# A decoder layer on one core: passage reordered, x2 of the later batches turned by way of DRAM and VectorE

### What is the reference?

```python
def reference(x, ctx, ...):           # x (4, 512, 512), ctx (4, 512, 256), float32
    x1 = layernorm(x + lightning_attn_with_gate(x) @ Wo)          # 16 heads of 32
    query, key = ctx @ xWq.T + bq, ctx @ xWk.T + bk
    attention = softmax(query @ key.T)                            # (4, 512, 512)
    x2 = layernorm(x1 + x1 @ attention.T)                         # 'bln,bmn->blm'
    gate = silu((x2 @ q8(gate_w)) * gate_scale)                   # 512 -> 1536
    up = (x2 @ q8(up_w)) * up_scale
    return layernorm(x2 + ((gate * up) @ q8(down_w)) * down_scale)
```

### What does the change do?

The list of the passage moves the last two attention turns and the third output product's first part ahead of the last head group's output turn, and splits the first xm stage into its TensorE part (`xm_ps`, early) and the rest (`xm_x2`). The x1 turns of later batches move one stage ahead. For batches 1 to 3 x2 is written to DRAM in 32x32 blocks, four writes a tile, read back as one transfer a tile, turned in place in 32x32 blocks by VectorE, and split from there by ScalarE and VectorE.

```diff
-XP_LATER = 18
+XP_LATER = 14
...
+    x2_dram = nc.dram_tensor("x2_scratch", (C, K, J, HD, J, HD), F32, kind="Internal").ap()
+    x2_rows = x2_dram.rearrange("t k q s r e -> t r s (k q) e")
+    x2_cols = x2_dram.rearrange("t k q s r e -> t (q s) k (r e)")
...
-                    ("X", "at", 0, 1), ("turned_back", b, g), ("ot_hi", b, g), ("ot_lo", b, g), ("X", "at", 2, 3), ("prep", b, 6),
-                    ("out", b, 0), ("X", "squares", 0), ("stats", b, 0), ("prep", b, 7), ("X", "xm", 0), ("prep", b, 8),
+                    ("X", "at", 0, 1), ("X", "at", 2, 3), ("out_part", b, 2), ("X", "xm_ps", 0),
+                    ("turned_back", b, g), ("ot_hi", b, g), ("ot_lo", b, g), ("prep", b, 6),
+                    ("out", b, 0), ("X", "squares", 0), ("X", "xm_x2", 0), ("stats", b, 0), ("prep", b, 7), ("prep", b, 8),
...
-            X_STAGES = [[], [("ctx_turn",)], [("ctx",)], [("qk",)], [("en", 0, 1), ("soft", 0, 1), ("x1_turn", 0)],
-                        [("x1_turn", 1), ("x1t", 0)], [("en", 2, 3), ("soft", 2, 3), ("x1_turn", 2), ("x1t", 1)],
-                        [("at", 0, 1), ("x1_turn", 3), ("x1t", 2)], [("at", 2, 3), ("x1t", 3)],
-                        [("xm", 0)], [("xm", 1)], [("xm", 2), ("xm", 3)], [("x2t", 0, 1)], [("x2t", 2, 3)], [], []]
+            X_STAGES = [[], [("ctx_turn",)], [("ctx",)], [("qk",), ("x1_turn", 0)],
+                        [("en", 0, 1), ("soft", 0, 1), ("x1_turn", 1), ("x1t", 0)], [("x1_turn", 2), ("x1t", 1)],
+                        [("en", 2, 3), ("soft", 2, 3), ("x1_turn", 3), ("x1t", 2)], [("at", 0, 1), ("x1t", 3)], [("at", 2, 3)],
+                        [("xm", 0)], [("xm", 1)], [("xm", 2), ("xm", 3)], [("x2_turn", 0), ("x2_turn", 1), ("x2t", 0, 1)],
+                        [("x2_turn", 2), ("x2_turn", 3), ("x2t", 2, 3)], [], []]
...
+                def turn_by_dma(b, t, src, rows, cols, stored, loaded, first=0):
+                    for r in range(J):
+                        sp.dma_start(rows[t, r], src[r * HD:(r + 1) * HD, t, :].rearrange("s (c e) -> s c e", e=HD)
+                                     ).then_inc(stored[t], 16)
+                    sp.wait_ge(stored[t], first + 16 * J * b)
+                    sp.dma_start(tb[:, :, t * P:(t + 1) * P], cols[t]).then_inc(loaded[t], 16)
+                def turn_x2(b, t):
+                    if b > 1 and t == 0:
+                        sp.wait_ge(x2t_done, C * b)
+                    sp.wait_ge(x2_ready, b * C + t + 1)
+                    turn_by_dma(b, t, x2n, x2_rows, x2_cols, x2_stored, x2_loaded)
...
                             load_x1_blocks(i + 2)
+                        if i + 1 < B:
+                            for t in range(C):
+                                turn_x2(i + 1, t)
+                        if i + 2 < B:
                             load_x1(i + 2)
...
+                    elif st[0] == "x2t" and not first_x(b):            # ScalarE
+                        act.wait_ge(u_ps, FT * b)
+                        for t in st[1:]:
+                            act.wait_ge(x2t_turned, C * (b - 1) + t + 1)
+                            nc.scalar.activation(x2t_hi[:, :, cols], tb[:, :, cols], ACT.Copy, scale=X2_SCALE
+                                                 ).then_inc(xhi_done, 1)
...
-                    elif st[0] == "x2t":                               # TensorE
+                    elif st[0] == "x2t" and first_x(b):
...
-                        pe.wait_ge(xp_done, xp_read(i, X2T + C - 1))   # first inner tile
+                        pe.wait_ge(x2t_done, C * i + C)
...
+                    elif st[0] == "x2_turn":                           # VectorE
+                        dve.wait_ge(x2_loaded[t], 16 * b)
+                        nc.vector.transpose(tb[:, :, cols], tb[:, :, cols]).then_inc(x2t_turned, 1)
+                    elif st[0] == "x2t" and not first_x(b):
+                        for t in st[1:]:
+                            dve.wait_ge(xhi_done, xhi(b, X2T + t))
+                            nc.vector.scalar_tensor_tensor(out=x2t_lo[:, :, cols], in0=tb[:, :, cols], scalar=X2_SCALE,
+                                                           in1=x2t_hi[:, :, cols], op0=ALU.mult, op1=ALU.subtract
+                                                           ).then_inc(x2t_done, 1)
```

More of the change, by code:

```diff
@@ L240, in b5_free, with out_bank @@
                 return B5_USES * b + n + 1
+            def out_bank(b, c):
+                return 5 if isinstance(b, int) and b == B - 1 and c == 2 else 6 + c % 2
             def b5_read(b, n):
@@ L393, in build @@
             x1b = s2("x1b", [P, K, N])
+            tb = s2("tb", [P, K, N])
             xw_loaded, cn_loaded = sem("xw_loaded"), sem("cn_loaded")
@@ L403, in build @@
             x1b_loaded = [sem(f"x1b{k}_loaded") for k in range(K)]
+            x2_stored = [sem(f"x2{t}_stored") for t in range(C)]
+            x2_loaded = [sem(f"x2{t}_loaded") for t in range(C)]
+            x2t_turned, x2t_done = sem("x2t_turned"), sem("x2t_done")
             ct_turned, ct_done = sem("ct_turned"), sem("ct_done")
@@ L442, in build @@
                      + [AT + m for m in range(C)] + [X2T + t for t in range(C)])
-            HIGHS_LATER = ([CT + k for k in range(KC)] + [QK, QK + 1, x1t_use(0), x1t_use(1), AT, AT + 1, x1t_use(2),
-                                                          AT + 2, AT + 3, x1t_use(3)] + [X2T + t for t in range(C)])
+            HIGHS_LATER = ([CT + k for k in range(KC)] + [QK, QK + 1]
+                           + [x1t_use(0), x1t_use(1), x1t_use(2), AT, AT + 1, x1t_use(3), AT + 2, AT + 3] + [X2T + t for t in range(C)])
             EN0 = KC + 2
@@ L449, in first_x @@
                 return isinstance(b, int) and b == 0
-            TURNS = [CT + k for k in range(KC)] + [x1t_use(t) for t in range(C)]
+            TURNS = [CT + k for k in range(KC)] + [x1t_use(t) for t in range(C)] + [X2T + t for t in range(C)]
             LATER = [n for n in range(XP_FIRST) if n not in TURNS]
@@ L621, in x_stage @@
                         nc.gpsimd.tensor_tensor(dst, w, w, ALU.mult).then_inc(sq_pool, 1)
-                    elif st[0] == "xm":
+                    elif st[0] in ("xm", "xm_x2"):
                         rstd_op(mv2, ve2, rstd2, st[1], mv2_ready, ve2_ready, rstd2_ready, b * C + st[1] + 1)
@@ L712, in x_stage @@
                             high(b, AT + m, att_hi[:, :, m * P:(m + 1) * P], blocks(b, AT + m), func=ACT.Copy)
+                    elif st[0] == "x2t" and not first_x(b):
+                        act.wait_ge(u_ps, FT * b)
+                        for t in st[1:]:
+                            cols = slice(t * P, (t + 1) * P)
+                            act.wait_ge(x2t_turned, C * (b - 1) + t + 1)
+                            nc.scalar.activation(x2t_hi[:, :, cols], tb[:, :, cols], ACT.Copy, scale=X2_SCALE
+                                                 ).then_inc(xhi_done, 1)
                     elif st[0] == "x2t":
@@ L822, in x_stage @@
                             turn(b, AT + m, lambda k: att[:, m, k * P:(k + 1) * P], range(K))
-                    elif st[0] == "xm":
+                    elif st[0] in ("xm", "xm_ps"):
                         t = st[1]
@@ L993, in x_stage @@
                             dve.wait_ge(x2k_ready, n - C)
+                        if b > 1:
+                            dve.wait_ge(x2_stored[t], 16 * J * (b - 1))
                         nc.vector.tensor_tensor(x2n[:, t, :], xp(b, XM + t)[:], x1n[:, t, :], ALU.add
@@ L1003, in x_stage @@
                             norm2(b, t)
+                    elif st[0] == "x2_turn":
+                        t = st[1]
+                        cols = slice(t * P, (t + 1) * P)
+                        dve.wait_ge(x2_loaded[t], 16 * b)
+                        nc.vector.transpose(tb[:, :, cols], tb[:, :, cols]).then_inc(x2t_turned, 1)
+                    elif st[0] == "x2t" and not first_x(b):
+                        for t in st[1:]:
+                            cols = slice(t * P, (t + 1) * P)
+                            dve.wait_ge(xhi_done, xhi(b, X2T + t))
+                            nc.vector.scalar_tensor_tensor(out=x2t_lo[:, :, cols], in0=tb[:, :, cols], scalar=X2_SCALE,
+                                                           in1=x2t_hi[:, :, cols], op0=ALU.mult, op1=ALU.subtract
+                                                           ).then_inc(x2t_done, 1)
                     elif st[0] == "x2t":
@@ L1007, in x_stage @@
                             low(b, X2T + t, x2t_lo[sl], x2t_hi[sl], blocks(b, X2T + t), scale=X2_SCALE)
+                        if st[-1] == C - 1:
+                            dve.drain().then_inc(x2t_done, C)
                 def inner_tile(i, f):
@@ L1461, in stage @@
                         pe.wait_ge(probs_done, 1 + J * G * (b + 1))
+                        if c == 2:
+                            pe.wait_ge(b5_done, b5_read(b, b5_use("gate", G - 1)))
                         for k in range(K - 1):
```

(8 more changed lines are left out.)

### What did one profiled run look like?

One profiled execution on the slowest core, in us unless ns is written; L12 is line 12 of the kernel. 1 busy time (PEld: TensorE's weight loads), 2 busy tenths in 40 slices (PEclk: granted clock), 3 DMA queues, 4 the chain that ended last, 5 costly groups with the idle time before them and its releaser, 6 DMA issues.

```text
span 639.2 us, 11916 instructions
## 1 busy us (share of the span) xinstructions
PE 617.8 (97%) x4449; PEld 392.6 (61%) x4449; DVE 431.7 (68%) x764; ACT 220.8 (35%) x438; POOL 331.1 (52%) x337
## 2 busy tenths in 40 slices
PE   5999999999999999997999899999999999999996
PEld 4776787768767786665845465455654555544444
DVE  4767866886778767798887854568454775445424
ACT  6334321343034303375434611157111472113310
POOL 4179674868486966748752232442324532335333
PEclk9999999999999999997899999999999999999999
DMA  6603313321224033441261050120511000000001
GB/s 213 182 18 101 99 34 106 108 82 49 98 61 136 33 99 84 127 106 34 69 153 27 14 103 17 49 50 0 99 33 43 22 0 0 1 33 34 0 1 66
DMA packets 65247, 41.33 MB, mean 65 GB/s; under 512 B 46272, under 2 KB 49088, under 8 KB 65216
## 3 DMA queue, kind: packets, MB, share of 16 engines
q1 hardware_dynamic: 64016, 40.40, 22.6%
q10 hardware_dynamic: 1200, 0.53, 0.3%
HBM read 32.53 MB, written 8.39 MB: 64 GB/s over the span
## 4 chain that ended last, share of the span: by engine, by line
PE 89%; DVE 5%; ACT 3%; DMA 1%; issue 1%; POOL 1%; SPq 0%; POOLq 0%; DVEq 0%; ACTq 0%
PE bank L845 25%; PE bank L1390 13%; PE bank L859 13%; PE bank L760 10%; PE bank L1401 7%; PE bank L1486 6%; PE bank L1350 3%; PE bank L1426 2%; PE bank L1355 2%; PE bank L775 2%; PE bank L1410 1%; DMA xy<-in_x_dram 1%; PE bank L1371 1%; PE bank L1436 1%; PE bank L1453 1%; DVE ot_lo L1633 1%
## 5 line engine op out<-in xcount | busy, mean ns | idle before, releaser
L845 PE MATMUL bank<-x2t_hi,wgu 128*128 128x512 f16 x384 | 145.7, 379 | 0.0
L845 PE MATMUL bank<-x2t_lo,wgu 128*128 128x512 f16 x384 | 145.5, 379 | 0.0
L636 POOL TENSOR_TENSOR fu_lo<-fu,fu_hi 128x512 f16<-128x512 f32 x48 | 56.3, 1173 | 123.8 <-ACT fu_hi L720 123.6
L726 ACT ACTIVATE th<-bank,tanh_scale 128x512 f32<-128x512 f32 x48 | 32.9, 686 | 121.4 <-PE bank L845 121.4
L859 PE MATMUL bank<-wdn,fu_hi 128*128 128x512 bf16 (+1 forms) x204 | 73.5, 367 | 0.0
L859 PE MATMUL bank<-wdn,fu_lo 128*128 128x512 bf16 (+1 forms) x204 | 73.5, 366 | 0.0
L1228 POOL TENSOR_TENSOR rs<-ss_e,neg_half 128x16 f32<-128x16 f32 x16 | 48.5, 3034 | 40.5 <-DVE ss_e L1624 40.5
L845 PEld LDWEIGHTS bank<-x2t_hi,wgu 128*128 128x128 f16 x384 | 37.5, 98 | 47.1 <-issue 4.4
L845 PEld LDWEIGHTS bank<-x2t_lo,wgu 128*128 128x128 f16 x384 | 37.6, 98 | 42.8
L1205 POOL TENSOR_TENSOR raw<-raw,magic 128x512 f32<-128x512 f32 x36 | 50.7, 1409 | 13.8 <-DVE magic L1567 13.8
L1013 DVE SCALAR_TENSOR_TENSOR tu<-th,bank 128x512 f32<-128x512 f32 x48 | 32.8, 683 | 26.5 <-ACT th L726 26.5
(11 more groups left out here) (211 smaller groups left out, 1421.8 us busy)
## 6 DMA issues: line engine op xcount, KB each, us to landing
xy<-in_x_dram SPq DMA_DIRECT2D x32, 256.0 KB, 4.2
x_scratch<-xy SPq DMA_DIRECT2D x16, 256.0 KB, 2.7
x1n<-x_scratch SPq DMA_DIRECT2D x16, 256.0 KB, 2.9
out_dram<-y SPq DMA_DIRECT2D x16, 256.0 KB, 2.0
raw<-in_L_ffn_gate_w_dram SPq DMA_DIRECT2D x12, 256.0 KB, 2.8
raw<-in_L_ffn_up_w_dram SPq DMA_DIRECT2D x12, 256.0 KB, 2.8
raw<-in_L_ffn_down_w_dram SPq DMA_DIRECT2D x12, 256.0 KB, 2.6
x1b<-x_scratch SPq DMA_DIRECT2D x48, 64.0 KB, 2.5
```

The costliest lines, as they stand in the source:

```text
L636: nc.gpsimd.tensor_tensor(fu_lo[:, f, :], fu[:, f % 2, :], fu_hi[:, f, :], ALU.subtract).then_inc(flo_done, 1)
L726: nc.scalar.activation(th[:, f % 2, :], bank[f % 2][:], ACT.Tanh, scale=tanh_scale[:, f:f + 1]).then_inc(th_done, 1)
L845: mm = nc.tensor.matmul(bank[first_bank + f % 2][:], wgu[:, w, k, f * P:(f + 1) * P], xt[:, k, :], start=(k + q == 0), stop=(k == K - 1 an ...
```

### How fast was the old version?

| what | value |
|---|---|
| time, median of 3 runs | 641.08 us (640.85 to 641.62) |
| profiled execution: its own time / its span | 640.95 us / 639.2 us |
| TensorE busy | 617.8 us (97%) |
| TensorE's share of the chain that ended last | 89% |
| VectorE busy, whole span | 431.7 us (68%) |
| VectorE busy, 286 to 320 us (the passage) | 30.22 of 34.00 us |
| TensorE's granted clock, 289 to 294 and 294 to 298 us | 0.78 and 0.50 |
| x2 of batch 1 normalized: tile 1 / tile 3 | 382.7 / 386.8 us |

### What did the forecast say?

TensorE was taken to bound the kernel, busy 617.8 of 639.2 us; 641.1 - 5.2 (x2 turns) - 1.7 (x1 turns) - 1 (passage) = 633.2 us, put at 634.0 for small new waits, range 628 to 643 us.

### Did it help?

Change in run time: -1.1%.

| | before | changed |
|---|---|---|
| median of 5 runs | 641.13 us (640.85 to 642.64) | 634.51 us (634.14 to 634.69) |
| span of the profiled execution | 639.2 us | 632.3 us |
| TensorE instructions | 4449 | 4401 |

The ratio is 0.9892, 95% interval 0.9879 to 0.9905: 6.6 us less. The 48 instructions that TensorE lost are the 16 turns of each of three batches.

What follows compares the result with a forecast made beforehand.

Steps and rivals of the forecast that it cites:

- The estimate of 5 us a tile: SyncE at batch changes: four issues of 0.49 us, 2.5 us of landing and one more issue per x2 tile.
- The forecast's worst case: Batch changes: small writes 2 us longer a tile, TensorE waits 4 to 5 us, half clock; about 648 us; slower 0.23.
- TensorE's hole of 4.4 us: Passage, before out 0: out_part 2 and the first xm product fill it; 1 us gain counted.
- small waits: Whole kernel, no place named: new waits raise the summed 633.2 us to the forecast 634.0 us.

### Why was the prediction right?

**The main cause.** TensorE's stream is the kernel's length, and the change takes the x2 turns of three batches out of it. With that part alone the kernel took 636.20 us beside 641.45, 5.25 us less, and in the whole change each of three batch changes is 1.75 us shorter, twice a turn of 0.87 us. Forecast were 5.2 us. The turns are not replaced on the chain: their work went to VectorE and the DMA queues, and TensorE never waited for it.

**The way through DRAM fits, with little room.** Forecast was that the last x2 tile would be ready 1.5 us before TensorE asks for it; the trace of the changed kernel shows 2.5 us at the first batch change (split by 399.97, taken up at 402.46) and 3.8 us at the other two. The estimate of 5 us a tile was near: in SyncE's stream the last two tiles there took 4.6 and 5.6 us from their first write to the end of the issue of their read. The Trainium skill, "DMA: Bandwidth & Descriptors", section Specifications, gives 512 bytes as the least transfer for full rate and says that below it the engines read, modify and write. No run here writes the same bytes in larger pieces, so that price is not measured; what the forecast needed was that such writes take no longer than such reads, and that held: a write of 64 KB in 128-byte pieces landed in 2.2 us (median of 48), a read of that form in 2.5 us before.

The forecast's worst case, TensorE waiting at each batch change and returning at half clock for about 648 us, was brought about by making each write twice: 647.83 us. The 13.6 us that this adds to the span are 9.0 us of waits and three times 1.86 us at the lower clock, less 1.0 us of an earlier start. The waits were shorter than the 4 to 5 us a batch that were forecast, and the lower clock, to which the forecast gave no price of its own, made up for it; that the two totals agree so well is luck. So the gain depends on a margin of 2.5 us, and past it the clock adds to the wait: 9.0 us of waits cost 14.6 us there.

**The x1 turns.** Forecast were 1.7 us, the whole wait of TensorE for x1t_lo. The first batch became 1.43 us shorter in the whole change, and by the same 1.43 us with that part alone (639.86 us beside 641.45). The wait for x1t_lo is gone in both, but one of 0.4 us for einv, a factor of the softmax, has come up in the same batch.

**The passage.** Forecast was 1 us, since VectorE would set its end whether or not TensorE's hole of 4.4 us is filled. That little would come of it was right: the hole moved from 289-294 us to 304-312 us, as waits of 3.8 us for normalized x2, and the feed-forward of the profiled execution starts 0.2 us earlier; with the new order alone the runs gave 1.3 us (0.8 to 1.9). The reason was right only in part. In the changed kernel the chain of waits runs through GpSimd's work from 294.70 to 311.38 us, and VectorE's last normalization of x2 waits 0.7 us for a factor of GpSimd's. Behind that the two chains compare as follows (start, length in us; two lines of the kernel before, then four of the changed one; L753 and L789 are the column norms, L775 and L811 the turns of the last two x2 tiles):

```profile
312.41 2.38 PE bank L753 x96
314.79 0.93 PE bank L775 x8
...
294.70 1.30 POOL raw L1257
...
310.36 1.02 POOL fu_hi L650
...
311.42 2.40 PE bank L789 x84
313.82 1.81 PE bank L811 x8
```

TensorE takes up the column norms 1.0 us earlier. But its granted clock fell to 0.50 in the moved hole (every window of 1 us from 309 to 318 us shows 0.50), so the turns behind the norms take 1.81 us instead of 0.93, and 0.2 us is left. This clock behind the moved hole is what the forecast did not count.

TensorE's last output product there matters too, which the forecast left out. When it was moved into the hole, TensorE had nothing to do ahead of the feed-forward, waited 4.0 us, started only 0.7 us earlier and ran the first 64 products in 16.72 us instead of 13.83, since its clock, at 0.50 from 315 us, came back only between 324 and 325 us: 636.13 us, 1.6 us longer than the changed kernel. The late product is useful where it stands.

**Why the gain came out smaller than its sum.** 5.2 + 1.7 + 1 made 7.9 us, cut to 7.1 for small waits; 6.6 were measured (6.9 in the spans). The mis-sized terms are the x1 turns by 0.3 us and the passage by up to 0.8. The 0.8 us taken off for small waits came from no row, so that the forecast 634.0 us lies only 0.5 us from the measured 634.51 is in part luck. What the passage gives within the whole is open: the three parts alone sum to 8.1 us, and its end scatters between executions, at 320.05, 320.43 and 321.85 us in three kernels that keep the old order of the passage.

### What carries over to other kernels?

Where one engine's stream is the kernel's length, a small recurring job that an engine with time to spare and a DMA queue can do instead can be worth its whole length (5.25 us for 5.2 here), as long as the new way is ready before the engine asks; write down both times from the trace, since the margin is the real risk. Filling a hole need not give its length (1.3 us of 4.4 here): first find who sets the end of that stretch. Moving work ahead can even cost time, if it leaves TensorE idle right before its longest dense stretch (1.6 us here).

### What did the runs show of the hardware that was not expected?

TensorE's granted clock fell with no idle time ahead of it. In the kernel before, windows of 1 us of TensorE (busy time, clock, DMA share, GB/s) show it:

```profile
312.00:313.00 1.00, 1.00 (x34) 1.00 0.00 0
313.00:314.00 1.00, 1.00 (x46) 1.00 0.00 0
314.00:315.00 1.00, 1.00 (x35) 1.00 0.00 0
...
316.00:317.00 1.00, 1.00 (x4) 0.50 0.04 14
```

The engine counts as busy throughout, but from 312.4 to 314.8 us it runs 96 products of a single column; then the clock is at 0.50, 1.2 GHz. The Trainium skill, "TensorE: Matmul & The Clock Gate", section What's actually happening, says that the gate goes by how busy the array has been of late and knows two levels. The two levels agree (1.00 and 0.50 in windows that hold no change). The profile's busy share was 1.00 in every window before the fall, so it gave no sign of it here.

Coming back had a price of 1.9 us after waits of 2.5 to 3.8 us (15.67 instead of 13.81 us for 64 products, with each x2 tile written twice), and 2.9 us after the 4.0 us wait that followed the column norms (16.72 instead of 13.83 us, with the last output product moved ahead).
